# Flamingo cross-attention and FP4 feed-forward: probabilities in two chunks per head pair, part of the x rounding on GpSimd, and a new order of the instructions

### What does this kernel compute?

```python
def fp4_quant_dequant(x):              # blocks of 16 along the last dimension
    scale = jnp.maximum(jnp.max(jnp.abs(xb), axis=-1, keepdims=True) / 6.0, 1e-12)
    xn = xb / scale
    idx = jnp.searchsorted(_MID, jnp.abs(xn))     # grid 0, .5, 1, 1.5, 2, 3, 4, 6
    return (_GRID[idx] * jnp.sign(xn) * scale).reshape(shape)

q = layernorm(x) @ Wq + bq;  k = ctx @ Wk + bk;  v = ctx @ Wv + bv
weights = softmax(q k^T / 4)           # 16 heads, 77 keys each
x = x + tanh(g_xattn) * ((weights v) @ Wo + bo)
xq = fp4_quant_dequant(layernorm(x))
h = silu(xq @ fp4(w_gate)^T) * (xq @ fp4(w_up)^T)
x = x + tanh(g_ffn) * (fp4_quant_dequant(h) @ fp4(w_down)^T)
```

### What does the change do?

There are three parts. The probabilities of heads 0 to 7 begin at column 0 and those of heads 8 to 15 at column 640, where they stood without a gap before; a head pair then lies in two chunks, and `values` has 16 products for a tile and is one step where it was two. For tiles 2 to 12 `x_add`, `x_sub` and `x_quant` run on GpSimd; since GpSimd's addition has no maximum in it, VectorE first takes the maximum in place in a step of its own, `x_floor`. The lists of steps of all engines are made anew, and with them the counts of products with zeros (`warm`) that TensorE does ahead of some steps. The five lists make up nearly all lines of the diff; only their first steps on TensorE and one stretch on GpSimd are shown.

```diff
+ON_POOL = [2, 3, 4, 5, 6, 7, 8, 9, 10, 11, 12]
+def column(h):
+    return h * S if h < NH // 2 else SC * P // 2 + (h - NH // 2) * S
+def head_pairs(c):
+    return [t for t in range(NH // 2) if column(2 * t) < (c + 1) * P and column(2 * t) + 2 * S > c * P]
 def head_base(c):
-    return min(c * P // S // 2 * 2, NH - SLOTS)
+    return min(2 * head_pairs(c)[0], NH - SLOTS)
...
-                    ins = act.activation(probs[:, p, hd * S:(hd + 1) * S], psS[:, g % 2, k * S:(k + 1) * S],
+                    ins = act.activation(probs[:, p, column(hd):column(hd) + S], psS[:, g % 2, k * S:(k + 1) * S],
                                          ACT.Exp, bias=negmax[:, p, hd:hd + 1], accum_out=rsum[:, p, hd:hd + 1])
...
+            def x_floor(n):                      # VectorE
+                done(dve, b_c, 1, n)
+                dve.tensor_scalar(xc[:, n % 2], xc[:, n % 2], C0, None, ALU.max).then_inc(b_cb, 1)
...
+            def x_add(n):                        # GpSimd
+                p = n % 2
+                if n - 1 not in ON_POOL:
+                    done(pool, b_t, 1, n - 1)
+                pool.wait_ge(b_cb, ON_POOL.index(n) + 1)
+                pool.tensor_tensor(xa[:, p], xc[:, p], xa[:, p], ALU.add).then_inc(b_t, 1)
+            def x_sub(n):
...
+                pool.tensor_tensor(xneg[:, p], xc[:, p], xa[:, p], ALU.subtract).then_inc(b_r, 1)
+            def x_quant(n):
...
+                pool.tensor_tensor(blocks(xq[:, p]), blocks(xneg[:, p]), per_block(xs[:, p], XB), ALU.mult).then_inc(b_q, 1)
...
-            def values(n, part, bank, after=None, warm=0):
+            def values(n, bank, after=None, warm=0):
                 for c, t in VALUES:
-                    if (c >= 6) != part:
-                        continue
...
-            context_T(0, warm=16)
-            keys_proj(1, warm=3)
+            context_T(0, warm=6)
+            keys_proj(1, warm=4)
             xn_T(0, 0, after=(s_cTs, 1), warm=14)
-            q_proj(0, 0)
-            scores(0, 0, warm=12)
+            q_proj(0, 0, warm=2)
             xn_T(1, 1, after=(s_kTs, 2))
-            q_proj(1, 1)
+            q_proj(1, 1, warm=2)
+            scores(0, 0, warm=3)
             values_in(0, after=(q_lo, 2))
+            scores(0, 1, warm=5)
             probs_T(0, 0, 0, after=(q_xnTs, 1))
-            scores(0, 1)
             values_rows(0, 0, 0, after_v=(s_vs, 2))
+            scores(1, 0, warm=2)
...
+            x_add(9)                             # GpSimd's list
+            x1_rstd(10)
+            x_sub(9)
+            x_quant(9)
+            h_sub(6)
...
```

More of the change, by code:

```diff
@@ L522, in _ @@
+            q_rounded(7, 1)
+            tanh(1, 0, 1)
+            exps(6, 0)
+            probs_out(5, 1, 0)
+            exps(6, 1)
+            tanh(1, 1, 0)
+            x_hi(2, 0)
+            probs_out(5, 2, 1)
+            tanh(1, 2, 1)
+            x_magic(3)
+            probs_out(6, 0, 1)
+            exps(6, 2)
+            sums_out(4, 0)
+            exps(6, 3)
+            tanh(2, 0, 0)
             weights_down(0, 1)
-            probs_out(5, 0, 1)
-            probs_out(5, 1, 0)
@@ L584, in _ @@
+            h_out(0, 0, 0)
+            exps(8, 1)
+            x_magic(4)
+            h_out(0, 1, 0)
+            x_magic(5)
+            sums_out(7, 1)
+            probs_out(7, 2, 0)
+            xn_out(10, 1)
+            exps(8, 2)
+            tanh(3, 1, 0)
+            exps(8, 3)
+            xn_out(11, 1)
+            tanh(3, 2, 1)
+            x_hi(4, 0)
+            exps(9, 0)
+            tanh(4, 0, 0)
             probs_out(8, 0, 1)
-            exps(9, 0)
+            h_magic(2)
             exps(9, 1)
@@ L672, in _ @@
-            h_out(6, 1, 1)
+            tanh(5, 0, 1)
+            h_out(2, 0, 0)
+            h_out(2, 1, 1)
+            x_magic(6)
+            probs_out(9, 0, 0)
+            exps(10, 0)
+            exps(10, 1)
+            xn_out(12, 0)
+            probs_out(9, 1, 1)
+            x_magic(7)
+            tanh(5, 1, 0)
+            x_hi(6, 0)
+            exps(10, 2)
+            probs_out(9, 2, 1)
+            h_magic(3)
+            exps(10, 3)
+            tanh(5, 2, 1)
+            q_rounded(12, 0)
@@ new lines, in _ @@
+            sums_out(9, 1)
+            probs_out(10, 0, 0)
+            tanh(6, 0, 0)
+            exps(11, 0)
+            h_magic(4)
+            exps(11, 1)
+            probs_out(10, 1, 0)
+            xn_out(13, 1)
+            tanh(6, 1, 1)
+            probs_out(10, 2, 0)
+            exps(11, 2)
+            x_hi(7, 0)
+            h_out(3, 0, 1)
+            exps(11, 3)
+            tanh(6, 2, 0)
+            tanh(7, 0, 1)
+            h_out(3, 1, 1)
+            h_out(4, 0, 1)
+            sums_out(10, 0)
@@ new lines, in _ @@
+            h_magic(5)
+            exps(12, 0)
+            x_magic(8)
+            h_out(4, 1, 1)
+            exps(12, 1)
+            tanh(7, 1, 0)
+            probs_out(11, 0, 1)
+            xn_out(14, 0)
+            probs_out(11, 1, 1)
+            q_rounded(13, 0)
+            exps(12, 2)
+            x_hi(8, 0)
+            exps(12, 3)
+            probs_out(11, 2, 1)
+            tanh(7, 2, 1)
+            x_magic(9)
+            xn_out(15, 1)
+            h_magic(6)
+            sums_out(11, 0)
@@ new lines, in _ @@
+            tanh(8, 0, 0)
+            exps(13, 0)
+            probs_out(12, 0, 1)
+            exps(13, 1)
+            h_out(5, 0, 0)
+            tanh(8, 1, 1)
+            q_rounded(14, 1)
+            probs_out(12, 1, 1)
+            tanh(8, 2, 0)
+            probs_out(12, 2, 0)
+            h_out(5, 1, 1)
+            x_hi(9, 0)
+            exps(13, 2)
+            exps(13, 3)
+            x_magic(10)
+            sums_out(12, 1)
+            probs_out(13, 0, 0)
+            tanh(9, 0, 1)
@@ L709, in _ @@
-            x_hi(13, 0)
+            probs_out(13, 2, 0)
+            h_magic(7)
+            x_magic(11)
+            tanh(9, 1, 0)
+            probs_out(14, 0, 1)
+            sums_out(13, 0)
+            exps(14, 2)
+            x_hi(10, 1)
+            exps(14, 3)
+            tanh(9, 2, 1)
+            h_out(6, 0, 0)
+            q_rounded(15, 0)
+            probs_out(14, 1, 0)
+            h_out(6, 1, 1)
+            tanh(10, 0, 0)
+            h_magic(8)
+            probs_out(14, 2, 0)
@@ new lines, in _ @@
+            exps(15, 0)
+            tanh(10, 1, 1)
+            x_hi(11, 1)
+            sums_out(14, 0)
+            exps(15, 1)
+            h_out(7, 0, 0)
+            tanh(10, 2, 0)
+            h_magic(9)
+            x_magic(12)
+            tanh(11, 0, 1)
+            exps(15, 2)
+            tanh(11, 1, 0)
+            x_magic(13)
+            exps(15, 3)
+            probs_out(15, 0, 1)
+            h_magic(10)
+            h_out(7, 1, 0)
+            h_out(8, 0, 1)
+            x_hi(12, 0)
@@ new lines, in _ @@
+            q_rest(2, 1)
+            norm_q_stats(6)
+            weights_add(1)
+            values_mask(1, 1, 0)
+            sum_inv(1)
+            norm_q_mean(5)
+            maxima(2, 0)
+            weights_sub(1)
+            norm_q_apply(4)
+            weights_scale(2)
+            norm_q_mean(6)
+            att_norm(0, 0)
+            maxima(2, 1)
+            q_rest(3, 1)
+            weights_scale(3)
+            weights_lo(0, 0)
+            x1_sum(0, 0)
+            sum_inv(2)
@@ new lines, in _ @@
+            x1_stats(0)
+            maxima(3, 0)
+            weights_add(2)
+            weights_lo(1, 1)
+            x1_mean(0)
+            weights_sub(2)
+            norm_q_apply(5)
+            x1_norm(0)
+            norm_q_apply(6)
+            att_norm(1, 1)
+            maxima(3, 1)
+            x_max(0)
+            norm_q_stats(7)
+            q_rest(4, 0)
+            x_scale(0)
+            weights_scale(4)
+            norm_q_stats(8)
+            norm_q_mean(7)
+            x1_sum(1, 0)
@@ new lines, in _ @@
+            maxima(4, 0)
+            x_inv(0)
+            x1_stats(1)
+            att_norm(2, 1)
+            sum_inv(3)
+            x1_mean(1)
+            weights_lo(2, 0)
+            weights_lo(3, 1)
+            x_a(0)
+            x1_sum(2, 1)
+            x1_norm(1)
+            x1_stats(2)
+            x_max(1)
+            x1_mean(2)
+            maxima(4, 1)
+            x_add(0)
+            att_norm(3, 1)
+            x_sub(0)
+            x1_norm(2)
+            x_quant(0)
+            norm_q_apply(7)
@@ L1174, in _ @@
+            q_rest(5, 0)
+            x_max(2)
+            x_scale(1)
+            x1_sum(3, 1)
+            x_inv(1)
+            weights_lo(4, 0)
+            x1_stats(3)
+            x_a(1)
+            weights_lo(5, 1)
+            maxima(5, 0)
+            x_lo(0, 1)
+            x1_mean(3)
+            norm_q_mean(8)
+            sum_inv(4)
+            weights_add(3)
             x_add(1)
@@ L1192, in _ @@
-            x_scale(2)
-            norm_q_mean(9)
-            q_rest(6, 1)
-            x_inv(2)
```

(456 more changed lines are left out.)

1476 lines of the change are left out of this document (486 added, 990 removed).

### Where does the old version spend its time?

How to read it: one execution, slowest core, us unless ns; L and a number is a source line. 1 busy time by engine, 2 the same in 40 slices (tenths; PEclk the granted TensorE clock), 3 DMA queues, 4 the chain that set the end, 5 groups by cost and what they waited for, 6 DMA issues and landing times.

```text
span 274.6 us, 6202 instructions
## 1 busy us (share of the span) xinstructions
PE 257.6 (94%) x1911; PEld 203.4 (74%) x1915; DVE 242.3 (88%) x636; ACT 183.9 (67%) x790; POOL 140.6 (51%) x178
## 2 busy tenths in 40 slices
PE   8879699768999999999999999999999999999996
PEld 3446597555777886888888878887787878788874
DVE  1588959999999999999899899998989999999893
ACT  1417659978978977685868888776797862525421
POOL 0278633882056367653562439191855646276540
PEclk9999659999999999999999999999999999999999
DMA  5993000000000000010000000000000000000011
GB/s 119 339 372 96 1 0 2 0 5 0 2 1 2 1 2 0 1 42 0 7 14 4 20 2 0 0 23 1 23 0 21 1 21 1 19 9 31 19 41 39
DMA packets 9063, 8.82 MB, mean 32 GB/s; under 512 B 1580, under 2 KB 8519, under 8 KB 9031
## 3 DMA queue, kind: packets, MB, share of 16 engines
q1 hardware_dynamic: 7255, 7.63, 8.7%
q10 hardware_dynamic: 1776, 0.79, 1.1%
HBM read 6.33 MB, written 2.10 MB: 31 GB/s over the span
## 4 chain that ended last, share of the span: by engine, by line
PE 62%; DVE 22%; issue 5%; POOL 5%; ACT 4%; DVEq 0%; POOLq 0%
PE psT L1906 11%; PE psO L2104 8%; PE psO L2048 6%; PE psG L2079 6%; PE psG L2084 5%; PE psG L2080 5%; PE psO L2061 4%; PE psO L1993 4%; PE psS L2012 3%; ACT probs L363 3%; PE psT L1901 3%; PE psS L2016 1%; DVE negmax L874 1%; POOL rstd L1682 1%; DVE wm L808 1%
## 5 line engine op out<-in xcount | busy, mean ns | idle before, releaser
L363 ACT ACTIVATE probs<-psS,negmax 128x77 f32<-128x77 f32 x256 | 80.1, 351 | 11.7 <-DVE negmax L874 11.3
L363 ACT ACTIVATION_READ_ACCUMULATOR probs<-psS,negmax 128x1 f32 x256 | 59.2, 232 | 0.0
L2104 PE MATMUL psO<-wdT,hT 128*128 128x256 f32 x180 | 43.7, 380 | 0.0
L2079 PE MATMUL psG<-wgh,xqh 128*128 128x512 f32 (+1 forms) x96 | 41.0, 427 | 0.8 <-DVE h L980 0.7
L1747 POOL TENSOR_TENSOR ha<-hc,ha 128x704 f32<-128x704 bf16 x15 | 24.1, 1604 | 26.9 <-DVE ha L1009 26.9
L2080 PE MATMUL psG<-wgl,xqh 128*128 128x512 f32 (+1 forms) x96 | 36.0, 375 | 0.0
L2104 PEld LDWEIGHTS psO<-wdT,hT 128*128 128x128 f32 x180 | 32.4, 190 | 4.0 <-issue 0.4
L1675 POOL TENSOR_TENSOR ve<-mv,eps 128x1 f32<-128x1 f32 x32 | 9.7, 303 | 49.6 <-DVE mv L913 33.9
L389 ACT ACTIVATE pT<-psT 128x512 f32<-128x512 f32 (+1 forms) x48 | 26.1, 551 | 9.9 <-PE psT L1906 9.6
L874 DVE TENSOR_REDUCE negmax<-psS 128x8 f32<-128x616 f32 x32 | 25.3, 791 | 4.4 <-PE psS L2016 4.3
L1906 PE MATMUL psT<-ident,probs 128*128 128x128 f32 x160 | 26.6, 283 | 2.5 <-ACT probs L363 2.2
(11 more groups left out here) (126 smaller groups left out, 615.8 us busy)
## 6 DMA issues: line engine op xcount, KB each, us to landing
out_x<-X SPq DMA_DIRECT2D x16, 128.0 KB, 1.7
X<-in_x SPq DMA_DIRECT2D x2, 512.0 KB, 10.4
wraw<-in_L_ffn_w_down SPq DMA_DIRECT2D x1, 704.0 KB, 9.6
wraw<-in_L_ffn_w_gate ACTq DMA_DIRECT2D x1, 640.0 KB, 8.9
wraw<-in_L_ffn_w_up SPq DMA_DIRECT2D x1, 640.0 KB, 8.1
vblk<-in_vmask SPq DMA_DIRECT2D x2, 320.0 KB, 7.6
X<-in_x SPq DMA_DIRECT2D x4, 128.0 KB, 6.0
X<-in_x SPq DMA_DIRECT2D x2, 256.0 KB, 9.7
```

The costliest lines, as they stand in the source:

```text
L363: ins = act.activation(probs[:, p, hd * S:(hd + 1) * S], psS[:, g % 2, k * S:(k + 1) * S], ACT.Exp, bias=negmax[:, p, hd:hd + 1], accum_ou ...
L2079: pe.matmul(o, xqh[:, p, k], wgh[:, k, at:at + w], start=(k == 0), stop=False)
L2104: ins = pe.matmul(psO[bank][:, 0:D], hT[:, n % 2, c * P:(c + 1) * P], wdT[:, c, :], start=(c == DOWN[0]), stop=(c == DOWN[-1]))
```

### How fast was the old version?

| what | before |
|---|---|
| time, median of 3 runs | 277.19 us |
| the profiled execution's own time | 276.51 us |
| its span in the profile | 274.6 us |
| TensorE (PE) busy | 257.6 us, 94% |
| VectorE (DVE) busy | 242.3 us, 88% |
| ScalarE (ACT) busy | 183.9 us, 67% |
| GpSimd (POOL) busy | 140.6 us, 51% |
| chain that ended last | PE 62%, DVE 22%, issue 5%, POOL 5%, ACT 4% |

### What happened to the run time?

Change in run time: -3.1%.

The changed kernel takes 267.89 us, the median of 4 runs (267.35 to 270.15), against 277.12 us before, now also a median of 4 runs; the ratio of the means is 0.969, with a 95% interval of 0.963 to 0.976.

What follows compares the result with a forecast made beforehand. The prediction took TensorE to bound about 100 to 220 us and VectorE the ramp; layout 1.5, ramp relief 2 and start 0.7 us sum to 4.2 us, 277.2 - 4.2 = 273.0 us, between 268.0 and 278.0 us.

Steps and rivals of the forecast that it cites:

- What bounds the middle: From about 100 to 220 us TensorE is always busy; only less TensorE work shortens the span, VectorE's relief buys nothing.
- The ramp: First 80 us or so, where VectorE limits: relief of about two tiles from the moved rounding, credited with 2 us.
- The layout: Values on TensorE, in the full stretch: 544 records become 512, saving 1.5 us that should come back whole.
- The start: Before the first transposes: six products with zeros instead of sixteen, so the loads decide, credited with 0.7 us.
- The strongest way to the other side: GpSimd's rounding arrives late, TensorE waits some 0.7 us in eleven tiles, about 281 us; slower by over 1%: chance 0.15.
- The moved amounts: Rounding of x over eleven tiles: VectorE loses 10 to 15 us, GpSimd gains about 33 passes, 25 us.

### Why was the prediction wrong?

**The main cause.** The kernel became 9.2 us faster, and about half of that is the rounding of x that VectorE no longer does: with it back on VectorE the changed kernel took 272.46 us instead of 267.89 us, and TensorE's waits for VectorE rose from 7.9 to 12.4 us. Three passes for each of the eleven tiles that nothing reads, added to VectorE in the changed kernel, brought 279.94 us. By the ratios, the new order alone, with TensorE's clock at full in the ramp, is worth 2.0 us, the rounding on GpSimd 4.3 to 5.4 us and the layout 1.1 to 2.2 us, 8.5 us in all; the smaller figures are those with the other part already there, and these differences are within the noise.

**What bounds the middle: wrong, and the step that failed.** The prediction read TensorE's 40.00 busy us of 40 (between 140 and 180 us of the old kernel) as the limit from 100 to 220 us, and so gave VectorE's relief nothing there. In the changed kernel it bought something there: putting the rounding back on VectorE took 2.1 us of TensorE's busy time between 91 and 144 us, although VectorE was busy for only 48.4 of these 53 us, and the lag of the tiles grew from 2.7 us at 91 us to 5.5 us at 144 us. TensorE follows one list; a step of it that waits for VectorE holds all that stand behind it, and VectorE's share need not be near 100% for that. The prediction looked for the worth of the relief in the idle time that TensorE had in the old kernel, but that time did not shrink: it went from 17.0 to 18.6 us. The relief kept new idle time from opening: the new order with the rounding on VectorE has 22.4 us of it with the old columns and 24.0 us with the new ones. How much the relief would have bought in the middle of the old order, which TensorE fills, was not tried. The Trainium skill, "Perfetto Trace Analysis", "Identifying the Most-Contended Engine", says that the busy share of the matmuls is not a good measure of how close a kernel is to the roofline, the limit set by TensorE's peak rate. The trace agrees: 94% and 93%, at times 9.2 us apart.

**The ramp: right.** Two microseconds were credited to VectorE's relief in the ramp, where the first tiles fill the engines and VectorE was the fuller one. In the changed kernel, between 68 and 91 us, TensorE was busy for 22.6 us with the rounding on GpSimd and for 20.5 us with it on VectorE, and the fifth tile came 2.7 us later.

**The clock: left out.** No term of the sum spoke of it, though the page of before shows it: in two slices near 30 us the granted clock is down to about half, after TensorE had waited 2.16 us for the exponentials. Eight products with zeros in that wait took the old kernel from 276.8 to 273.4 us. The new order has products with zeros ahead of the second, third and fourth scores too, and in its profiled run the ramp was at full clock. This cannot simply be added: the new order with its full clock brought 2.0 us, less than the zeros alone in the old order, so beyond the clock it brought nothing by itself that these runs show.

**The layout: right in size, by luck.** The prediction took a seventeenth of the values' records, 1.5 us in all, and expected it back whole. One product less saves 0.22 us of a tile's step, 3.5 us in all, and only a part of it reached the time: 2.2 us with the rounding on VectorE, in the old order and in the new, and 1.1 us, which is within the noise, with the rounding on GpSimd. Two errors, of the size and of how much comes back, cancelled.

**The start: its worth was not isolated.** For fewer products with zeros before the first transposes 0.7 us were credited, as the loads would then decide. A load does decide: the keys' products wait 0.55 us for their weights and begin at 6.63 us, and the first scores start 1.8 us earlier. But the first tile's residual sum starts only 0.2 us earlier, although the clock's fall is gone as well, and no run changed these products alone.

**The strongest way to the other side** was a late rounding on GpSimd, for which TensorE would wait 0.7 us in each tile. TensorE's waits for the rounded x come to 0.2 us in the whole run, and that is one wait for a tile that VectorE rounds. The moved amounts were right: VectorE's busy time fell by 12.9 us, of which the rows of the rounding show 11.5 us (10 to 15 forecast), and 22.2 us went onto GpSimd (25 forecast).

### What carries over to other kernels?

Where engines run fixed lists and wait for one another, two of them can bound the same stretch, though one shows 99% busy and the other 91%, as here between 91 and 144 us: test it by adding passes that nothing reads to the one in doubt, and see what they cost. Read the clock line of the page before the busy shares; in the old kernel, filling one wait of TensorE in the ramp with products of zeros, which kept its clock at full, brought 3.5 us, more than the layout of the values (2.2 us). The parts of a change were not additive here, so undo them in the changed kernel as well as doing them alone in the old one.

### What did the hardware show beyond that?

GpSimd's passes lengthen some of VectorE's. Two lines of the changed kernel's timeline:

```profile
228.87 1.66 POOL L1768 TENSOR_TENSOR ha<-hc,ha 128x704 f32<-128x704 bf16 x1 [0.81 <-DVE ha L1029]
229.04 1.63 DVE L927 TENSOR_SCALAR xn<-X,mv,rstd 128x256 f32<-128x256 f32 x1
```

VectorE's normalisation has a median of 404 ns; here it takes 1.63 us and ends 0.14 us behind GpSimd's subtraction. It is no single case: of the 23 VectorE records of the changed kernel that last over 0.5 us and over 1.6 times the median of their kind, 20 end 0.02 to 0.28 us behind the end of a GpSimd instruction. One of the passes that were added to VectorE took 636 ns on average where the same form took 253 ns beside it; that GpSimd is the cause there too was not isolated. The Trainium skill, "SBUF — State Buffer", "SBUF: two separate sides", says that the two engines share a pair of ports, which GpSimd, or VectorE in some kinds of instruction, holds for a whole instruction while the other is blocked. The two lines agree with that, as the long instruction ends right behind GpSimd's. So work moved to GpSimd can give VectorE back less than its passes are long, where such passes meet.

In the values, an unbroken step of 34 records took 1.34 us and one of 32 took 1.12 us, 0.11 us for each record dropped, while the two steps of 18 and 14 records (0.84 and 0.66 us) differ by 0.045 us for each. The product that went was one of three in a row into the same part of PSUM; that this is why it was dear was not tested.
